# Main attention: two fp32r parts in the two halves of TensorE's rows, scores and maxima issued in turns

### What is the reference?

```python
# B = 4, N = 1024 tokens, NH = 16, HD = 16
q, k, v = (hidden_states @ W + b  for each of Wq, Wk, Wv), reshaped to heads
scores = einsum('bhqd,bhkd->bhqk', q, k) / sqrt(HD)
mod = sigmoid(hidden_states @ cg_W + cg_b + (cons_vec @ am_W + am_b))
scores = scores * mod.transpose(0, 2, 1)[..., None]
probs = softmax(scores, axis=-1)
ctx = einsum('bhqk,bhkd->bhqd', probs, v)
```

### What was edited?

The split makes two fp32r parts instead of three bf16 parts, and three products instead of six: 48 rows, with one row for the maximum 49. Even heads lie in rows 0 to 63 of the stacks and odd heads in rows 64 to 127. The maxima are computed in an order in which each test uses the half of the rows that the neighbouring score does not use. The issue order becomes score chunk, test, score chunk, test for every head, with the weighing behind every second head. The rows of maxima have one fp32r part. The copy of the context out of PSUM moves from VectorE to ScalarE.

```diff
@@ -1578,11 +1578,25 @@
 GROUPS = HEADS // GROUP
-SPLIT = 3
-PRODUCTS = ((0, 0), (0, 1), (1, 0), (0, 2), (2, 0), (1, 1))
+SPLIT = 2
+PRODUCTS = ((0, 0), (0, 1), (1, 0))
 STACK = HD * len(PRODUCTS)
-MAX_PARTS = 2
+SIDES = 2
+PAIRS = HEADS // SIDES
+def side_at(side, first, n):
+    return slice(side * P // SIDES + first, side * P // SIDES + first + n)
+def maximum_of(x):
+    k, chunk = divmod(x, QC)
+    side = 1 - k % SIDES
+    pair, t = divmod(k // SIDES, ST)
+    return pair * SIDES + side, t, chunk
@@ -1594,7 +1608,6 @@
     MAXIMA = GROUP * QC
-    HALF_STEP = "scores", "test", "scores", "test", "weigh", "test", "test"
@@ -1640,16 +1653,15 @@
         mod = m.sb("mod", [P, SEQ])
-        rest = m.sb("rest", [P, SEQ])
-        parts = [m.sb(f"parts{n}", [P, SPLIT, SEQ], BF16) for n in range(2)]
-        q_stack = m.sb("q_stack", [P, HEADS, SEQ], BF16)
-        k_stack = m.sb("k_stack", [P, HEADS, SEQ], BF16)
+        parts = [m.sb(f"parts{n}", [P, SPLIT, SEQ], F32R) for n in range(2)]
+        q_stack = m.sb("q_stack", [P, PAIRS, SEQ], F32R)
+        k_stack = m.sb("k_stack", [P, PAIRS, SEQ], F32R)
+        ones = m.sb("ones", [1, SEQ])
         v_raw = m.sb("v_raw", [P, ST, DIM])
...
         neg_max = m.sb("neg_max", [P, GROUP * ST])
-        max_rest = m.sb("max_rest", [GROUP * ST, P])
-        neg_maxT = m.sb("neg_maxT", [GROUP * ST, MAX_PARTS, P], BF16)
+        neg_maxT = m.sb("neg_maxT", [GROUP * ST, P], F32R)
         probs = [[m.sb(f"probs{n}_{j}", [P, SEQ]) for j in range(GROUP)] for n in range(2)]
...
@@ -1700,15 +1712,9 @@
                 engine.nop(nofuse=True)
-                left = proj[n]
-                engine.tensor_copy(parts[n][:, 0, :], left[:, :])
-                for s in range(1, SPLIT):
-                    engine.drain()
-                    engine.tensor_tensor(rest[:, :], left[:, :], parts[n][:, s - 1, :], ALU.subtract)
-                    left = rest
-                    engine.drain()
-                    last = engine.tensor_copy(parts[n][:, s, :], left[:, :])
-                last.then_inc(parts_ready[n], 1)
+                engine.tensor_copy(parts[n][:, 0, :], proj[n][:, :])
+                engine.drain()
+                engine.tensor_tensor(parts[n][:, 1, :], proj[n][:, :], parts[n][:, 0, :].bitcast(F32), ALU.subtract).then_inc(parts_ready[n], 1)
                 engine.drain()
@@ -1722,21 +1728,25 @@
                         sp.wait_ge(parts_ready[n], b * DC + c + 1)
-                        sp.dma_start(d[f"{name}_parts"][:, c, :, :].rearrange("s p t -> p s t"), parts[n][:, :, :]).then_inc(parts_out[n], 16)
+                        sp.dma_start(d[f"{name}_parts"][:, c, :, :].rearrange("s p t -> p s t"), parts[n][:, :, :].bitcast(F32)).then_inc(parts_out[n], 16)
...
                         for r, product in enumerate(PRODUCTS):
-                            sp.dma_start(tile[r * HD:(r + 1) * HD, 8 * c:8 * c + 8, :], d[f"{name}_parts"][product[n], c, :, :].rearrange("(h j) t -> j h t", j=HD)).then_inc(stack_in[c], 16)
+                            for side in range(SIDES):
+                                sp.dma_start(tile[side_at(side, r * HD, HD), PAIRS // DC * c:PAIRS // DC * (c + 1), :].bitcast(F32),
+                                             d[f"{name}_parts"][product[n], c, :, :].rearrange("(h s j) t -> s j h t", s=SIDES, j=HD)[side]).then_inc(stack_in[c], 16)
...
                     sp.wait_ge(rows_ready, turn + 1)
-                    sp.dma_start(d["max_rows"][g, :, :, :].rearrange("s r q -> r s q"), neg_maxT[:, :, :]).then_inc(max_out, 16)
+                    sp.dma_start(d["max_rows"][g, :, :], neg_maxT[:, :].bitcast(F32)).then_inc(max_out, 16)
                     sp.wait_ge(max_out, turn * 16 + 16)
-                    sp.dma_start(q_stack[STACK:STACK + MAX_PARTS, g * GROUP:(g + 1) * GROUP, :].rearrange("s h t -> s (h t)"), d["max_rows"][g, :, :, :].rearrange("s r q -> s (r q)")).then_inc(max_in, 16)
+                    for side in range(SIDES):
+                        sp.dma_start(q_stack[side_at(side, STACK, 1), g * GROUP // SIDES:(g + 1) * GROUP // SIDES, :].bitcast(F32),
+                                     d["max_rows"][g, :, :].rearrange("(h s t) q -> s h (t q)", s=SIDES, t=ST)[side:side + 1]).then_inc(max_in, 16)
@@ -1787,8 +1797,8 @@
                 sp.wait_ge(one_row, 1)
-                rows = slice(STACK, STACK + MAX_PARTS)
-                sp.dma_start(k_stack[rows, 1:, :], k_stack[rows, 0:1, :].to_broadcast([MAX_PARTS, HEADS - 1, SEQ])).then_inc(ones_in, 16)
+                for side in range(SIDES):
+                    sp.dma_start(k_stack[side_at(side, STACK, 1), :, :].bitcast(F32), ones[:, None, :].to_broadcast([1, PAIRS, SEQ])).then_inc(ones_in, 16)
                 store_parts(0, 0)
@@ -1833,9 +1843,10 @@
                             pe.wait_ge(stack_in[half], of * 16 * STACK_DMAS + 16 * STACK_DMAS)
-                        (j, t), chunk = divmod(x // QC, ST), x % QC
-                        h = g % GROUPS * GROUP + j
-                        pe.matmul(take_test()[:, :], q_stack[0:STACK, h, t * P:(t + 1) * P], k_stack[0:STACK, h, chunk_at(chunk)], start=True, stop=True).then_inc(test_done, 1)
+                        j, t, chunk = maximum_of(x)
+                        pair, side = divmod(g % GROUPS * GROUP + j, SIDES)
+                        rows = side_at(side, 0, STACK)
+                        pe.matmul(take_test()[:, :], q_stack[rows, pair, t * P:(t + 1) * P], k_stack[rows, pair, chunk_at(chunk)], start=True, stop=True).then_inc(test_done, 1)
                     elif kind == "rows":
@@ -1846,12 +1857,17 @@
-                def scores(g, t, j):
-                    h = g * GROUP + j
+                def scores(b, g, t, j, queue):
+                    pair, side = divmod(g * GROUP + j, SIDES)
+                    rows = side_at(side, 0, STACK + 1)
                     tile = take_unit()
                     for chunk in range(QC):
-                        last = pe.matmul(tile[:, chunk_at(chunk)], k_stack[0:STACK + MAX_PARTS, h, t * P:(t + 1) * P], q_stack[0:STACK + MAX_PARTS, h, chunk_at(chunk)], start=True, stop=True)
-                    last.then_inc(unit_done, 1)
+                        step = pe.matmul(tile[:, chunk_at(chunk)], k_stack[rows, pair, t * P:(t + 1) * P], q_stack[rows, pair, chunk_at(chunk)], start=True, stop=True)
+                        if chunk == QC - 1:
+                            step.then_inc(unit_done, 1)
+                        if queue:
+                            do_test(b, *queue.pop(0))
@@ -1872,23 +1888,17 @@
                         if t == 0:
-                            pe.wait_ge(max_in, (b * GROUPS + g + 1) * 16)
-                        heads_done = 0
+                            pe.wait_ge(max_in, (b * GROUPS + g + 1) * 16 * SIDES)
+                        queue = list(tests)
                         weight = (b, s - 1, last) if s > 0 else None if first else (b - 1, STEPS - 1, False)
-                        for half in range(QC):
-                            queue = tests[len(tests) * half // QC:len(tests) * (half + 1) // QC]
-                            for what in plan.HALF_STEP:
-                                if what == "scores":
-                                    scores(g, t, 2 * half + heads_done)
-                                    heads_done = 1 - heads_done
-                                elif what == "test":
-                                    if queue:
-                                        do_test(b, *queue.pop(0))
-                                elif weight:
-                                    weigh(*weight[:2], half, weight[2])
-                            for x in queue:
-                                do_test(b, *x)
+                        for j in range(GROUP):
+                            if queue and queue[0][0] == "rows":
+                                do_test(b, *queue.pop(0))
+                            scores(b, g, t, j, queue)
+                            if weight and j % 2 == 1:
+                                weigh(*weight[:2], j // 2, weight[2])
+                        for x in queue:
+                            do_test(b, *x)
                         for n, half in units:
...
@@ -1937,9 +1947,16 @@
+                def take_context(turn):
+                    wait(act, result_ready, turn)
+                    act.wait_ge(pv_done, turn * ST + ST)
+                    act.activation(context[:, :], acc[:, :], ACT.Copy).then_inc(context_ready, 1)
                 def turn(b, first, last):
...
                     for s, (g, t, units, _) in enumerate(plan.steps(first, last)):
+                        if t == plan.CONTEXT_AT and not (first and g == 0):
+                            take_context(b * GROUPS + g - 1)
                         wait(act, pv_done, b * STEPS + s - 1)
...
@@ -2002,29 +2020,24 @@
-                def take_context(turn):
-                    dve.wait_ge(pv_done, turn * ST + ST)
```

(26 more changed lines are left out.)

### What does the profiler show before the change?

The page is one execution under the profiler, slowest core; times in us unless marked ns, Lnnn a source line. Parts: engine busy times, 40 slices in busy tenths (PEclk is TensorE's granted clock), DMA queues, the critical chain, the costliest instruction groups (busy, mean ns, idle before and its releaser), DMA issues. The chain is left out here.

```text
span 3691.2 us, 45117 instructions
## 1 busy us (share of the span) xinstructions
PE 3013.8 (82%) x14970; PEld 1709.3 (46%) x14971; DVE 2372.3 (64%) x3826; ACT 1326.5 (36%) x1575; POOL 856.8 (23%) x530
## 2 busy tenths in 40 slices
PE   7814888845998996798799899896999999998986
PEld 4402677645998995122223222221444444444443
DVE  4567676545666664677677676783676666676673
ACT  2100211121443432155455455454343344343331
POOL 1200566512554443010110111000211111121110
PEclk9855899957999998599999899997999999999998
DMA  3100343351222223403303312301010011011011
GB/s 118 69 30 6 79 90 81 52 191 59 51 57 76 56 33 68 72 12 60 67 9 55 69 37 28 59 5 49 12 33 16 35 44 44 10 56 55 6 44 58
DMA packets 121862, 189.35 MB, mean 51 GB/s; under 512 B 35453, under 2 KB 85650, under 8 KB 115280
## 3 DMA queue, kind: packets, MB, share of 16 engines
q1 hardware_dynamic: 94960, 152.80, 16.1%
q0 software_dynamic: 26752, 34.64, 5.9%
HBM read 124.65 MB, written 61.08 MB: 50 GB/s over the span
## 5 line engine op out<-in xcount | busy, mean ns | idle before, releaser
L2015 DVE TENSOR_REDUCE main_neg_max_half<-main_test 128x1 f32<-128x512 f32 x1024 | 652.1, 685 | 235.8 <-PE main_test L1838 222.0
L1945 ACT ACTIVATE main_probs<-main_score 128x1024 f32<-128x1024 f32 x512 | 501.0, 1022 | 433.9 <-PE main_score L1853 433.4
L1838 PE MATMUL main_test<-main_k_stack,main_q_stack 96*128 96x512 bf16 x1024 | 385.9, 409 | 112.5 <-DVE main_neg_max_half L2015 70.0
L2541 ACT ACTIVATE packed_probs<-packed_score 128x1024 f32<-128x1024 f32 x256 | 262.3, 1024 | 443.7 <-PE packed_score L2424 440.6
L2660 DVE TENSOR_REDUCE packed_neg_max_half<-packed_test 128x1 f32<-128x512 f32 x512 | 332.3, 686 | 96.1 <-PE packed_test L2405 88.1
L1853 PE MATMUL main_score<-main_q_stack,main_k_stack 98*128 98x512 bf16 x1024 | 311.8, 388 | 19.8 <-ACT main_mod L1929 6.0
L1838 PEld LDWEIGHTS main_test<-main_k_stack,main_q_stack 96*128 96x128 bf16 x1024 | 85.8, 98 | 520.0 <-DVE main_neg_max_half L2015 460.7
L1865 PE MATMUL main_acc<-main_probs,main_v 128*32 128x512 f32 x2048 | 279.6, 615 | 5.9 <-DVE main_context L2007 4.3
L2405 PE MATMUL packed_test<-packed_k_a,packed_q_a 128*128 128x512 f32 x512 | 213.2, 457 | 84.3 <-DVE packed_neg_max_half L2660 63.0
L2436 PE MATMUL packed_acc<-packed_probs,packed_v 128*64 128x512 f32 x1024 | 260.5, 616 | 0.0
L2605 POOL TENSOR_TENSOR packed_q_a<-packed_raw_q,packed_q_a 64x1024 fp32r<-64x1024 f32 x32 | 75.9, 2372 | 680.3 <-ACT packed_k_a L2581 679.5
(11 more groups left out here) (398 smaller groups left out, 6418.4 us busy)
## 6 DMA issues: line engine op xcount, KB each, us to landing
keep_ffn_w_raw<-in_l_w SPq DMA_DIRECT2D x16, 1024.0 KB, 6.0
keep_ffn_w_raw<-in_l_w SPq DMA_DIRECT2D x24, 512.0 KB, 4.5
main_q_stack<-scratch_q_parts SPq DMA_DIRECT2D x48, 256.0 KB, 9.9
main_k_stack<-scratch_k_parts SPq DMA_DIRECT2D x48, 256.0 KB, 19.3
packed_rden<-scratch_rden SPq DMA_DIRECT2D x32, 256.0 KB, 3.5
scratch_q_parts<-main_parts SPq DMA_DIRECT2D x8, 768.0 KB, 4.0
scratch_k_parts<-main_parts SPq DMA_DIRECT2D x8, 768.0 KB, 6.0
scratch_xn<-linattn_xn SPq DMA_DIRECT2D x4, 1024.0 KB, 6.6
```

Of the source, the lines that this page charges most:

```text
L1838: pe.matmul(take_test()[:, :], q_stack[0:STACK, h, t * P:(t + 1) * P], k_stack[0:STACK, h, chunk_at(chunk)], start=True, stop=True).then_i ...
L1945: act.activation(probs[t % 2][j][:, :], take_unit()[:, :], ACT.Exp).then_inc(unit_used, 1)
L2015: dve.tensor_reduce(neg_max_half[:, x // QC, x % QC:x % QC + 1], take_test()[:, :], AX.X, ALU.max, negate=True).then_inc(test_used, 1)
L2541: act.activation(probs[h % 2][t % RING][:, :], take_unit()[:, :], ACT.Exp).then_inc(unit_used, 1)
```

### How fast was the old version?

| what | value |
|---|---|
| median of 3 executions | 3695.44 us (3692.11 to 3699.65) |
| the profiled execution's own time | 3692.97 us |
| its span | 3691.2 us |
| mean granted TensorE clock | 0.902 |
| TensorE busy | 3013.8 us (82%) |
| VectorE busy | 2372.3 us (64%) |
| ScalarE busy | 1326.5 us (36%) |
| weight load of a "max" test (bf16), mean of 1024 | 98 ns |
| first and last "max" test matmul | 1493.2 and 2493.5 us |

### Faster or slower?

Slower: a run takes 7.2% more time than it did.

The changed kernel takes 3963.52 us (median of 4 executions, 3951.97 to 3993.48) against 3697.55 us before (median of 4, the three above and one more): a ratio of 1.072, 95% interval 1.0668 to 1.0772. The profiled execution took 3958.84 us, its span is 3957.0 us, and the mean granted clock fell from 0.902 to 0.823.

The account below looks back on a forecast made before the run. The prediction took VectorE's queue of maxima, in a loop with the last test and the weighing, to set the pace at nearly full TensorE clock. It summed 3695 + 60 - 20 = 3735 us, range 3640 to 3830.

Parts of the forecast that it names:

- VectorE's maxima, the test ahead of the weighing and the weighing form a loop: Main attention: with two test buffers kept, this cycle holds each half step at 3.15 us, including 0.63 us of VectorE waiting.
- The other way out that was named: Main attention, fast side: halves overlap fully, half step falls from 3.15 us toward 2.52 us, ending near 3580 us.
- A score chunk behind the weighing and the longer fp32r weight load: Main attention half steps: second matmul adds 0.22 us, weights take 0.19 us against 98 ns; likeliest 0.25 us each, +60 us.
- Other steps, the context copy on ScalarE and shorter splits and maxima rows: Outside the steady half steps: copy leaves VectorE (16 times 1.21 us), ScalarE gives part back; together -20 us.
- The clock may fall for a part of the stage: Main attention, slow-side risk outside the sum: overlapping halves idle TensorE, a lower clock stretches the 1.00 us weighing, +50 to 100 us.

### Why was the prediction wrong?

The main cause of the 266 us is TensorE's clock. Between the first and the last weighing of the main attention its mean granted clock fell from 0.97 to 0.71; of 255 half steps none had run wholly at 1.2 GHz before, and 106 did after, at 4.77 us each in place of 3.15. This stretch grew by 249 us, and some 150 to 180 us of that are the clock: 149 us came back in a run of the changed kernel whose clock was brought back to 0.94, and the half steps that saw the lower clock took 178 us longer than the same ones of the old kernel with the new issue order, whose clock was 0.95. Most of the rest is the new issue order: as the only edit to the old kernel it made the stretch 77 us longer and the kernel 72 us slower (3780.29 us).

Two things are shown to move the clock here. The first is how many rows of the array each matmul works in, which the change halved. With half the rows as the only edit to the old kernel (three of six products left out, 50 rows for a score) the clock in the stretch fell from 0.97 to 0.85 and the kernel went from 3702.62 to 3794.98 us, although a half step at the full clock still took 3.14 us with TensorE busy for 3.00 us of it. With 15 rows of zeros more in each matmul the changed kernel went from 3963.52 to 3844.09 us and its clock there from 0.71 to 0.90, with TensorE busy for 2.88 us of a half step of 3.30 us in both. The second is how much of the time TensorE works: with 1024 superfluous matmuls more it was busy for 3.21 us of a half step in place of 2.88, the clock there was 0.90, and the kernel took 3851.76 us. With both edits it took 3815.91 us at 0.94. Half the rows by themselves gave 0.12 of the fall of 0.26, so they are the one large cause that was isolated, and not the whole of it.

Step by step:

- "VectorE's maxima, the test ahead of the weighing and the weighing form a loop, so parallel rows bring nothing while it binds." Right. At the full clock the two halves do run side by side (score and test start 0.01 us apart), and the half step is still not shorter, but 3.30 us against 3.15. The other way out that was named, a half step falling toward VectorE's 2.52 us, did not come.
- "A score chunk behind the weighing and the longer fp32r weight load cost 0.25 us in each of 240 half steps, +60 us." The sign was right and the size too large: 0.15 us, 37 us. With the order as the only edit, in bf16, the half step also went to 3.31 us. So two things seem to balance in the changed kernel: the side by side start gives the score's time back (putting score and test on the same half cost 0.23 us), and the first fp32r test takes longer to feed VectorE (0.54 us behind the end of the weighing in place of 0.43, though no score delayed it). No run tried fp32r by itself.
- "Other steps, the context copy on ScalarE and shorter splits and maxima rows bring -20 us." No run measured these savings by themselves, and no gain shows. The sum left out a cost in the same steps: with the new issue order alone the stretch grew by 77 us, of which 38 are the steady half steps and 39 the steps with projections or denominators and a little clock.
- "The clock may fall for a part of the stage because the overlap leaves TensorE idle, +50 to 100 us." This is the step that failed. It stood outside the sum as a risk, so the forecast put it at nothing; it came to some 150 to 180 us; and its reason was at most a part of the cause. TensorE does idle more in a half step at the full clock (busy for 2.88 of 3.30 us, before for 3.00 of 3.14). But with score and test on the same half, where most of the overlap is gone and TensorE is busy for 3.22 of 3.53 us, the clock stayed at 0.73 between first and last weighing, and the kernel took 4048.78 us. The rows read there, a window of maxima alone at 0.50, were 96-row matmuls with gaps; what 48 rows in place of 96 do to the clock was not priced at all, and by themselves they cost 92 us. That TensorE is some 90% busy in the 895 us of the stage, before (793 us) and after (810 us), says nothing of it either, since slower matmuls count as busy for longer.

The forecast had the direction right, +40 us by its own sum, for the order and the longer weight loads. Most of the 266 us came from the clock, which that sum did not hold.

The Trainium skill, "TensorE: Matmul & The Clock Gate", section "Part 1: The HAM clock gate (the "warmup" mystery)", has the clock set by how busy the engine has been of late. Matmuls added into idle time raised it here (0.71 to 0.89 in the 895 us of the stage), which agrees. But with only the rows halved in the old kernel it fell from 0.97 to 0.83 there, although TensorE was busy for the same 3.00 us of a half step at the full clock, so busy time alone does not account for it, and the measurement decides.

What stays open: half the rows alone took the stretch's clock to 0.85 and the change took it to 0.71. How the rest divides between the order (0.97 to 0.95 by itself), the overlap, the idle time and fp32r was not measured, and no run tried fp32r or the row halves in the old kernel by themselves. A clock that has fallen also slows the step (TensorE is then busy in all of the 4.77 us), so the shares need not add up. Nor was the changed kernel run with its old order, which would price the other steps on their own.

### What carries over to other kernels?

Before a contraction is shortened from 96 rows to 48 in a kernel whose pace another engine sets, ask what the saved work was doing for TensorE's clock: here 15 rows of zeros in each matmul were worth 119 us. Compare TensorE's busy time between stretches at the same clock. Read the granted clock of the stage beside the busy share, and look for an instruction that the change does not touch (the weighing, 615 to 846 ns) to tell a clock from a cost. Where a chain of two buffers sets the step, put the matmul that feeds it first behind a long block; a score of 0.22 us placed in between cost 0.16 us in each turn.

### What did the runs show of the hardware that I had not expected?

- The granted clock moved with the rows in use: the old kernel's columns and order at 48 rows instead of 96 gave 0.85 instead of 0.97 (first to last weighing), and the changed kernel's at 63 instead of 48 gave 0.90 instead of 0.71.
- Rows of zeros count: the 15 rows added to the changed kernel held nothing but zeros.
- Superfluous matmuls can make a kernel faster: 1024 more, 112 us less.
- Two matmuls in the two row halves, each with its own weight load, start 0.01 us apart; on the same half, behind the weighing, the second starts 0.33 us later.
- A weight load can run beside a matmul of the same rows: in the old kernel those of two 98-row scores ran from 2002.37 us, beside two 96-row tests.
- The overlap is worth more at the lower level: a half step at 1.2 GHz takes 4.77 us with it, 5.44 us with most of it gone, against 3.30 and 3.53 us at the full clock.
